# Attention projection in three reduced-precision products spread over the heads' blocks, separate rows for the attention shifts, and extra matmuls in the routing's gaps

## The chip, the cores and the metric

The kernel runs on one core of a Trainium2 chip. A core has five engines with their own instruction streams: TensorE (PE; its weight loads are listed apart as PEld), VectorE (DVE), ScalarE (ACT), GpSimd (POOL) and SyncE (SP, which here only issues DMAs). They meet by semaphores. The metric is the device time of one execution in microseconds; lower is better. Before the change, three runs took 1368.54, 1370.99 and 1371.25 us, median 1370.99 us.

## The reference

The input `x` is 2 x 2048 tokens of 256 channels. Three layers are applied, each on a layer norm of the running sum:

```python
def ffn(x, Ws, bs, W1, b1, W2, b2):          # 8 experts, 1024 hidden, 4096 tokens
    route_prob = softmax(xf @ Ws + bs).T      # 8 x 4096
    route_vals, routes = top_k(route_prob, 512)
    h = gelu(einsum('ekd,edf->ekf', xf[routes], W1) + b1[:, None, :])
    out = (einsum('ekf,efd->ekd', h, W2) + b2[:, None, :]) * route_vals[..., None]
    return zeros.at[routes].add(out)

def attn(x, W_qkv, b_qkv, W_proj, b_proj):    # 16 heads of 16, causal, 2048 tokens
    q, k, v = heads of (x @ W_qkv + b_qkv);  q, k = rope(q), rope(k)
    y = softmax(mask(q @ k.T / 4)) @ v
    return y @ W_proj + b_proj

x = x + 0.5 * ffn(layernorm(x));  x = x + attn(layernorm(x));  x = x + 0.5 * ffn(layernorm(x))
```

So each FFN picks for each expert the 512 tokens with the highest probability, works on them alone, and adds the results back by row.

## The kernel before

`macaron` runs `ffn`, `attend` and `ffn` one after the other. The order of the work is written out by hand: each engine's function is a program of its own, and a `wait_ge` on a semaphore holds everything behind it on that engine.

**The FFN** (`ffn`). Tokens are turned on PE, logits and softmax follow, and then the routing. The threshold of each expert is found digit by digit: 15 times (`DIGITS`), DVE counts how many probabilities reach each of three candidates (L743), PE sums the counts over partitions in a matmul of three columns (`same` is the stationary operand, L592), and DVE fixes the digit (L758 to L762). Then PE turns the thresholds (L595), and counts members and ranks (L602 to L611). For each expert DVE builds one-hot rows (`hot`, L801), PE compacts the chosen tokens into slot numbers in 32 small matmuls (L621) and one more (L628), POOL gathers the rows by indirect DMA, PE turns them (L636). The expert's products (`up`, `down`, L643 to L645) are each made of three products of values split into an upper and a rest part of type fp32r. Experts 0 and 1 are compacted before the first `up`; later ones between products.

**The attention's first part** (`attend`, up to L1496). Eight blocks `i` of 512 tokens are projected to q and k, rotated, split into two parts and stored to DRAM (`qk_dram`). For each block PE sums squares and products (`stats`, L1347), and ACT writes from them the block's shift rows, 16 rows of 512 (`shifts`, L1261), which SP stores (`m_dram`). The shift rows lie in two places of one tile, `mrow[64:80, i % 2]`, so `shifts(i)` first waits until the store of block `i - 2` has landed. Behind `shifts(7)` on ACT stands `upper(7)` (L1244), which waits for the landing of block 5's q and k, then the exponentials. POOL loads the rows of head group 0 (`first_rows`), for which PE's first scores wait.

**The attention's main part.** There are 8 groups `g` of four heads (`NG`), four blocks of 512 queries in each (`q`, 0 to 3), and for block `q` 4(q+1) key chunks of 128, one *step* each; `blk` is 4g + q. In a step PE makes the scores of two units of two heads (L1406), ACT takes the exponential (L1302) with three score buffers in PSUM, POOL masks the chunks on the diagonal (L1212), and PE makes the weighted sums of a step two earlier (`weighted`, L1422). The last eight steps of a block alternate narrower chunks on the diagonal with full ones; block 0 has only the four diagonal ones. At the end of a block DVE turns and scales the sums (`head_outputs`, L1557 to L1561) and, after the second group of a pair (g odd), turns the pair's outputs into `yo` (L1566).

Such a pair's block is projected in two *half rounds*, of two chunks of 128 tokens each (`project`, L1436, type f32). They stand behind the weighted sums of steps 2 and 4 of a host block: `hosts` puts them one block later (q = 3: two blocks later, so in block 1 of the next group). DVE adds each half round to `X` (L1604). When a block of tokens has all its heads, DVE makes its layer-norm statistics (L1572 to L1590) and, in the last group, the normalised rows (L1594). The last block's two half rounds come after everything.

## Time and profile before

The profiled execution took 1371.33 us, its span from the first to the last instruction is 1369.6 us.

| | us |
|---|---|
| profiled execution | 1371.33 |
| span | 1369.6 |
| PE busy / PEld busy | 1133.3 / 668.9 |
| ACT busy | 874.0 |
| DVE busy | 670.5 |
| POOL busy | 372.2 |
| mean granted TensorE clock | 0.905 |

Busy times are shares of a span made of stages with different limits, so they are read by stage. By the start times of its instructions the first FFN takes from 0 to about 324 us, the attention's first part to 496, its main part to 1058, the second FFN the rest. The rows below give start times from the span's start; a timeline row merges like instructions that follow one another, its second number is their whole length, and the bracket is the engine's idle time just before them with what ended it.

### The profile page before, as it was taken

What the parts mean: (1) busy time and instruction counts of PE and PEld (TensorE: products, weight loads), DVE (VectorE), ACT (ScalarE), POOL (GpSimd) and SP (SyncE); (2) the same over time, 40 slices, a digit from 0 to 9 for tenths busy, and PEclk for the clock granted to TensorE, in tenths of its full rate; (3) what the DMA queues carried; (4) which work ended last, traced back from release to release, by engine and by line L of the source; (5) the groups of instructions that cost most, each with busy time, mean ns of one, the idle gap of its engine ahead of it and who ended that gap; (6) DMA issues with size and microseconds to landing.
All of it is one profiled execution on the core that took longest, in us unless ns stands there. A gap on an engine that the chain in (4) does not pass through costs nothing. (4 is left out here: it accounts for less than half of the span.)

```text
span 1369.6 us, 20299 instructions
## 1 busy us (share of the span) xinstructions
PE 1133.3 (83%) x7616; PEld 668.9 (49%) x7616; DVE 670.5 (49%) x1510; ACT 874.0 (64%) x1164; POOL 372.2 (27%) x421
## 2 busy tenths in 40 slices
PE   3427999994579859999999999999996625999996
PEld 2225988984335413333333333333332414898895
DVE  5577777752578810321114221111254577777762
ACT  4503556551448659899999999999995211645642
POOL 0004566551100211312121212121210004456652
PEclk9756999997779969999999999999998755999998
DMA  6801354442535979514342425242131401445532
GB/s 232 307 0 45 110 138 112 121 78 54 166 118 192 180 208 190 75 20 55 40 63 32 59 36 65 30 64 31 49 137 58 160 0 31 114 103 139 128 80 25
DMA packets 81547, 131.67 MB, mean 96 GB/s; under 512 B 7208, under 2 KB 61192, under 8 KB 78088
## 3 DMA queue, kind: packets, MB, share of 16 engines
q1 hardware_dynamic: 68456, 110.36, 32.2%
q0 software_dynamic: 12992, 20.00, 8.4%
q8 instruction: 62, 1.02, 0.3%
q14 instruction: 37, 0.30, 0.1%
HBM read 88.06 MB, written 42.21 MB: 95 GB/s over the span
## 5 line engine op out<-in xcount | busy, mean ns | idle before, releaser
L1302 ACT ACTIVATE probs<-psum 128x1024 f32<-128x1024 f32 (+3 forms) x640 | 512.3, 963 | 37.5 <-PE psum L1406 35.5
L1422 PE MATMUL psum<-probs,v_ones 128*32 128x512 f32 (+3 forms) x2560 | 303.6, 546 | 3.1 <-POOL probs L1212 2.5
L1406 PE MATMUL psum<-q_rows,k_rows 49*128 49x512 f32 (+3 forms) x1280 | 244.0, 442 | 13.6 <-ACT probs L1302 10.6
L1406 PEld LDWEIGHTS psum<-q_rows,k_rows 49*128 49x128 f32 x1280 | 111.4, 186 | 264.8 <-ACT probs L1302 243.0
L1212 POOL TENSOR_SCALAR_AFFINE_SELECT probs<-probs 128x256 f32<-128x256 f32 x256 | 110.1, 436 | 471.8 <-ACT probs L1302 468.8
L411 POOL DMA_INDIRECT xg<-xn_dram,idx x64 | 119.6, 1868 | 309.1 <-DVE idx L815 294.4
L491 ACT ACTIVATE hT<-psum,b1T 128x512 f32<-128x512 f32 x128 | 88.1, 688 | 160.0 <-PE psum L645 159.9
L1557 DVE STREAM_TRANSPOSE o_turned<-psum 128x512 f32<-128x512 f32 x32 | 22.9, 716 | 299.9 <-PE psum L1422 299.9
L643 PE MATMUL psum<-weights_upper,hT_upper 128*128 128x256 f32 x512 | 145.5, 284 | 0.0
L644 PE MATMUL psum<-weights_rest,hT_upper 128*128 128x256 f32 x512 | 144.0, 281 | 0.0
L645 PE MATMUL psum<-weights_upper,hT_rest 128*128 128x256 f32 x512 | 143.9, 281 | 0.0
L825 DVE TENSOR_TENSOR hT_rest<-hT,hT_upper 128x512 fp32r<-128x512 f32 x128 | 86.0, 690 | 71.3 <-ACT hT_upper L486 70.1
L643 PE MATMUL psum<-xgT_upper,weights_upper 128*128 128x512 f32 x256 | 102.6, 401 | 6.1 <-DVE xgT_rest L820 6.1
L644 PE MATMUL psum<-xgT_rest,weights_upper 128*128 128x512 f32 x256 | 103.9, 406 | 0.0
L645 PE MATMUL psum<-xgT_upper,weights_rest 128*128 128x512 f32 x256 | 102.5, 400 | 0.0
L643 PEld LDWEIGHTS psum<-weights_upper,hT_upper 128*128 128x128 f32 x512 | 96.8, 189 | 2.0 <-DVE hT_rest L825 0.4
L644 PEld LDWEIGHTS psum<-weights_rest,hT_upper 128*128 128x128 f32 x512 | 96.5, 188 | 0.1
L645 PEld LDWEIGHTS psum<-weights_upper,hT_rest 128*128 128x128 f32 x512 | 96.2, 188 | 0.0
L1422 PEld LDWEIGHTS psum<-probs,v_ones 128*32 128x32 f32 x2560 | 51.1, 109 | 81.9 <-issue 62.2
L1325 PE MATMUL psum<-xnT,wqk 128*128 128x512 f32 x128 | 65.1, 661 | 18.6 <-ACT qk_biased L1238 18.0
L486 ACT CAST hT_upper<-hT 128x512 fp32r<-128x512 f32 x128 | 76.5, 611 | 0.0
L1604 DVE TENSOR_TENSOR X<-X,psum 128x512 f32<-128x512 f32 x32 | 22.0, 687 | 109.2 <-PE psum L1436 109.2
(195 smaller groups left out, 1481.5 us busy)
## 6 DMA issues: line engine op xcount, KB each, us to landing
room<-in_L_ffn_W_dram SPq DMA_DIRECT2D x32, 1024.0 KB, 5.8
qk_dram<-qk_parts SPq DMA_DIRECT2D x16, 1024.0 KB, 6.5
q_rows<-qk_dram SPq DMA_DIRECT2D x42, 256.0 KB
k_rows<-qk_dram SPq DMA_DIRECT2D x42, 256.0 KB
X<-in_L_attn_x_dram SPq DMA_DIRECT2D x8, 512.0 KB, 7.7
xn_dram<-room SPq DMA_DIRECT2D x4, 1024.0 KB, 4.3
x_dram<-X SPq DMA_DIRECT2D x1, 4096.0 KB, 16.8
X<-x_dram SPq DMA_DIRECT2D x8, 512.0 KB, 5.7
```

The source lines that it names most:

```text
L411: pool.indirect_dma_start(out=xg[:, e % 2, k, :], out_offset=None, in_=xn_dram, in_offset=bass.IndirectOffsetOnAxis(ap=idx[:, e % NIDX, k: ...
L486: act.copy(h_upper[:, f, :], hT[:, f, :]).then_inc(s["h_hi"], 1)
L491: act.activation(hT[:, f, :], hps[f % 3][:, :], ACT.Gelu_apprx_tanh, bias=b1T[:, e, f:f + 1]).then_inc(s["h_done"], 1)
L643: pe.matmul(out, a[0], b[0], start=first, stop=False)
L644: pe.matmul(out, a[0], b[1], start=False, stop=False)
L645: return pe.matmul(out, a[1], b[0], start=False, stop=last)
L825: dve.tensor_tensor(h_rest[:, f, :], hT[:, f, :], h_upper[:, f, :].bitcast(F32), ALU.subtract).then_inc(s["h_split"], 1)
L1212: pool.affine_select(blk, blk, [[0, 2], [1, P]], ALU.is_ge, 0.0, base=0, channel_multiplier=-1).then_inc(s["masked"], 1)
L1302: act.activation(pr_[:, n % RING_P, :, c0:BLK], src[:, n % RING_S, :, c0:BLK], ACT.Exp, scale=SCALE).then_inc(s["expd"], 1)
L1325: m = pe.matmul(qkp[t % 2][:, :], wqk[:, k, t, :], xT[:, i % 2, k, :], start=(k == 0), stop=(k == KC - 1))
L1406: m = pe.matmul(ps[2 * (n % RING_S) + tl][:, c0:BLK], kr[g % 2][rows, pr, kt * P:(kt + 1) * P], qr[g % 2][rows, pr, q * BLK + c0:(q + 1) * ...
L1422: m = pe.matmul(ps[6 + blk % 2][32 * j:32 * j + 32, c0:BLK], va[:, b * TC + kt, (h0 + j) * VW - HS * (g % 2):(h0 + j) * VW - HS * (g % 2) ...
```

## The change

Four edits. The projection works on `y_upper`, `y_rest`, `wproj_upper` and `wproj_rest` (type fp32r) in three products for each chunk of 128 tokens, and the chunks are jobs of their own, placed at the steps of `JOB_STEPS` in blocks 1 to 3 of every group (there are 60 of them; the last four come at the end, in four banks). `shifts(i)` writes to rows of its own for each pair of blocks. `keep_clock(n)` puts n matmuls of 512 columns (type f32, output never read) at five places of the routing. DVE splits the projection's weights once, and each pair's outputs each time.

```diff
+                spare = b2[:, 0:2, :].rearrange("p e c -> p (e c)")
+                def keep_clock(n):
+                    for _ in range(n):
+                        pe.matmul(ps[5][:, :], same[:, :], spare, start=True, stop=True)
...
                 m.then_inc(s["probs_turned"], 1)
+                keep_clock(1)
                 for i in range(DIGITS):
                     pe.wait_ge(s["counted"], START + i + 1)
                     pe.matmul(turn[1][:, 0:3], same[:, :], cnt[:, :], start=True, stop=True
                               ).then_inc(s["total_ready"], 1)
+                    if i + 1 < DIGITS:
+                        keep_clock(1)
...
                 m.then_inc(s["ranked"], 1)
+                keep_clock(2)
...
-                for e in range(2):
-                    compact(e)
-                    slot_values(e)
+                compact(0)
+                slot_values(0)
+                keep_clock(3)
+                compact(1)
+                slot_values(1)
                 turn_gathered(0)
+                keep_clock(2)
...
+JOB_STEPS = (((2, 6), (2, 6, 10), (2, 6, 10, 14)), ((2, 5), (2, 5, 8, 10), (2, 4, 7, 9, 12, 14)))
...
-    rounds = [(g, q, half) for g in range(1, NG, 2) for q in range(QB) for half in range(2)]
-    hosts = [min(g * QB + (q + 1 if q < QB - 1 else q + 2), NG * QB) for g, q, half in rounds]
+    jobs = [(g, q, c) for g in range(1, NG, 2) for q in range(QB) for c in range(CPB)]
+    places = {}
+    for g in range(NG):
+        for q in range(1, QB):
+            for t in JOB_STEPS[g == NG - 1][q - 1]:
+                n = len(places)
+                if n < len(jobs) and jobs[n][0] * QB + jobs[n][1] < g * QB + q:
+                    places[n] = (g * QB + q, first_step[g * QB + q] + t)
...
+    def region(n):
+        if n not in places:
+            return ps[n % CPB][:, 0:C]
+        return ps[7 - places[n][0] % 2][:, 0:C]
...
-                    act.wait_ge(m_stored[i % 2], START + 16 * (i // 2))
                     act.wait_ge(s["stats_ready"], START + i + 1)
-                    act.activation(mrow[64:64 + H, i % 2, :], statp[64:64 + H, :], ACT.Identity,
+                    act.activation(mrow[16 * (i - i % 2):16 * (i - i % 2) + H, i % 2, :], statp[64:64 + H, :], ACT.Identity,
...
-                    for c in range(2):
-                        at = (2 * half + c) * P
-                        m = pe.matmul(ps[6 + banks[n]][:, c * C:(c + 1) * C], yo[:, q % 2, at:at + P],
-                                      wp[:, g % GPB // 2, :], start=True, stop=True)
+                    rows, p = slice(c * P, (c + 1) * P), g % GPB // 2
+                    pe.matmul(region(n), y_upper[:, q, rows], wp_upper[:, p, :], start=True, stop=False)
+                    pe.matmul(region(n), y_upper[:, q, rows], wp_rest[:, p, :], start=False, stop=False)
+                    pe.matmul(region(n), y_rest[:, q, rows], wp_upper[:, p, :], start=False, stop=True
...
-                        dve.transpose(yo[:, r, :], pairs[:, q, :]).then_inc(s["yo_ready"], 1)
+                        dve.transpose(ot[:, :], pairs[:, q, :]).then_inc(s["y_turned"], 1)
+                        dve.tensor_copy(y_upper[:, q, :], ot[:, :]).then_inc(s["y_rounded"], 1)
+                        dve.tensor_tensor(y_rest[:, q, :], ot[:, :], y_upper[:, q, :].bitcast(F32), ALU.subtract
...
-                        dve.tensor_tensor(x, x, ps[6 + banks[n]][:, :], ALU.add).then_inc(s["added"], 1)
-                        if half == 1 and g % GPB == GPB - 1:
+                        dve.tensor_tensor(x, x, region(n), ALU.add).then_inc(s["added"], 1)
+                        if c == CPB - 1 and g % GPB == GPB - 1:
+                            dve.wait_ge(s["added"], START + n + 1)
                             statistics(g // GPB * QB + q)
...
+                    if blk == 1:
+                        dve.tensor_copy(wp_upper[:, :, :], wp[:, :, :]).then_inc(s["wproj_split"], 1)
+                        dve.tensor_tensor(wp_rest[:, :, :], wp[:, :, :], wp_upper[:, :, :].bitcast(F32), ALU.subtract
```

Three places show what is moved. The first is PE in the routing of either FFN, from the turned probabilities on. Before:

```order
L586 MATMUL psum<-consts,probs 128x128 x2
L592 MATMUL psum<-cnt,consts 128x3 x15
L595 MATMUL psum<-consts,spread 128x128
L602 MATMUL psum<-ones_bf,members 128x128 x4
L605 MATMUL psum<-members,before_bf 128x512
```

Now (line numbers are those of the changed kernel; `b<-` with 512 columns, L582, is `keep_clock`):

```order
L593 MATMUL psum<-consts,probs 128x128 x2
L582 MATMUL psum<-b_100,consts 128x512
L600 MATMUL psum<-cnt,consts 128x3
L582 MATMUL psum<-b_100,consts 128x512
L600 MATMUL psum<-cnt,consts 128x3
```

A wide matmul now stands ahead of each of the 15 three-column ones, so each of these waits for it too if it comes early.

The second is PE in block 1 of group 1, with the first projection. Scores are L1406 before and L1431 now, weighted sums L1422 and L1447, the projection L1436 and L1461 to L1463. Before:

```order
L1406 MATMUL psum<-q_rows,k_rows 128x256 x4
L1422 MATMUL psum<-probs_3668,v_ones 32x384 x4
L1436 MATMUL psum<-wproj,yo_3670 128x256 x2
L1406 MATMUL psum<-q_rows,k_rows 128x512 x4
L1422 MATMUL psum<-probs_3668,v_ones 32x512 x4
L1406 MATMUL psum<-q_rows,k_rows 128x128 x4
L1422 MATMUL psum<-probs_3668,v_ones 32x256 x4
L1436 MATMUL psum<-wproj,yo_3670 128x256 x2
```

Now:

```order
L1431 MATMUL psum<-q_rows,k_rows 128x256 x4
L1447 MATMUL psum<-probs_3690,v_ones 32x384 x4
L1461 MATMUL psum<-wproj_upper_3695,y_upper_3692 128x256
L1462 MATMUL psum<-wproj_rest_3696,y_upper_3692 128x256
L1463 MATMUL psum<-wproj_upper_3695,y_rest_3693 128x256
L1431 MATMUL psum<-q_rows,k_rows 128x512 x4
L1447 MATMUL psum<-probs_3690,v_ones 32x512 x4
L1431 MATMUL psum<-q_rows,k_rows 128x128 x4
L1447 MATMUL psum<-probs_3690,v_ones 32x256 x4
```

One chunk stands where two stood, and after step 4 (sums of 256 columns) none; the next job comes two steps later.

The third is PE at the end of the last group, from the sums of step 12 on. Before:

```order
L1422 MATMUL psum<-probs_3668,v_ones 32x256 x4
L1406 MATMUL psum<-q_rows,k_rows 128x512 x4
L1422 MATMUL psum<-probs_3668,v_ones 32x512 x4
L1422 MATMUL psum<-probs_3668,v_ones 32x128 x4
L1422 MATMUL psum<-probs_3668,v_ones 32x512 x4
L1436 MATMUL psum<-wproj,yo_3670 128x256 x4
```

Now:

```order
L1431 MATMUL psum<-q_rows,k_rows 128x512 x4
L1447 MATMUL psum<-probs_3690,v_ones 32x512 x4
L1447 MATMUL psum<-probs_3690,v_ones 32x128 x4
L1461 MATMUL psum<-wproj_upper_3695,y_upper_3692 128x256
L1462 MATMUL psum<-wproj_rest_3696,y_upper_3692 128x256
L1463 MATMUL psum<-wproj_upper_3695,y_rest_3693 128x256
L1447 MATMUL psum<-probs_3690,v_ones 32x512 x4
L1461 MATMUL psum<-wproj_upper_3695,y_upper_3692 128x256
```

The last chunk of block q = 2 (job 59) now stands right ahead of the last weighted sums; before, that block's projection was finished after step 4.

## Rows read from the trace of the kernel before

**Rows 1.** Groups of instructions, page: line, names, count | busy, mean ns | idle before, releaser.
```profile
L1302 ACT ACTIVATE probs<-psum 128x1024 f32<-128x1024 f32 (+3 forms) x640 | 512.3, 963 | 37.5 <-PE psum L1406 35.5
```
**Rows 2.** Timeline of ACT, block 1 of group 3: start, length, [idle before].
```profile
718.50 2.49 ACT L1302 ACTIVATE probs<-psum 128x1024 f32<-128x1024 f32 x4 [0.85 <-PE psum L1406]
722.16 11.11 ACT L1302 ACTIVATE probs<-psum 128x1024 f32<-128x1024 f32 x12 [1.16 <-PE psum L1406]
```
**Rows 3.** Waits of ACT from 725 to 773 us: total, times, longest.
```profile
ACT probs L1302 <- PE psum L1406: 2.2, 4, 0.9
```
**Rows 4.** Timeline of PE around the first half round of that block.
```profile
716.90 1.13 PE L1436 MATMUL psum<-wproj,yo 128*128 128x256 f32 x4
717.96 0.73 PE L1406 MATMUL psum<-q_rows,k_rows 49*128 49x512 f32 x4
718.62 1.06 PE L1422 MATMUL psum<-probs,v_ones 128*32 128x512 f32 x8
719.62 0.44 PE L1406 MATMUL psum<-q_rows,k_rows 49*128 49x128 f32 x4
```
**Rows 5.** Timeline of PE, group 2, two full steps one after the other.
```profile
689.50 1.06 PE L1422 MATMUL psum<-probs,v_ones 128*32 128x512 f32 x8
...
691.33 1.07 PE L1422 MATMUL psum<-probs,v_ones 128*32 128x512 f32 x8
```
**Rows 6.** Timeline of PE, first FFN, expert 0's second product (fp32r parts).
```profile
137.14 0.28 PE L645 MATMUL psum<-weights_upper,hT_rest 128*128 128x256 f32 x1
137.26 0.28 PE L643 MATMUL psum<-weights_upper,hT_upper 128*128 128x256 f32 x1
```
**Rows 7.** Timeline of ACT ahead of the attention's main part.
```profile
486.38 0.68 ACT L1261 ACTIVATE m_rows<-psum,offset 16x512 fp32r<-16x512 f32 x1 [13.68 <-DMA m_dram<-m_rows]
...
491.56 0.68 ACT L1261 ACTIVATE m_rows<-psum,offset 16x512 fp32r<-16x512 f32 x1 [2.57 <-DMA m_dram<-m_rows]
492.26 1.90 ACT L1244 CAST qk_parts<-rotated 128x2048 fp32r<-128x2048 f32 x1
494.18 1.28 ACT L1302 ACT_TABLE_LOAD   x1
...
497.36 3.35 ACT L1302 ACTIVATE probs<-psum 128x1024 f32<-128x1024 f32 x4 [1.89 <-PE psum L1406]
```
**Rows 8.** Timeline of PE in the same stretch.
```profile
476.05 0.40 PE L1347 MATMUL psum<-squares,heads_bf 128*32 128x512 bf16 x2
...
496.52 1.54 PE L1406 MATMUL psum<-q_rows,k_rows 49*128 49x512 f32 x6 [2.40 <-issue]
```
**Rows 9.** DMA issues, 458.9 to 459.6 and 460.8 to 462 us: KB each, us to landing.
```profile
qk_dram<-qk_parts SPq DMA_DIRECT2D x2, 1024.0 KB, 25.7
...
q_rows<-m_dram POOLq DMA_DIRECT2D x2, 16.0 KB, 21.5
```
**Rows 10.** DVE in the statistics and normalised rows of q = 2: stretch, busy.
```profile
1031.39:1038.05 6.66, 6.03 (x30) 1.00 0.01 1
```
**Rows 11.** Timeline of DVE at the attention's end.
```profile
1046.44 0.72 DVE L1557 STREAM_TRANSPOSE o_turned<-psum 128x512 f32<-128x512 f32 x1 [8.40 <-PE psum L1422]
...
1050.81 0.69 DVE L1604 TENSOR_TENSOR X<-X,psum 128x512 f32<-128x512 f32 x1 [0.18 <-PE psum L1436]
```
**Rows 12.** Groups of DVE, first routing (40 to 125 us): DVE's waits for the counts' sums.
```profile
L758 DVE SCALAR_TENSOR_TENSOR keep<-psum,consts 128x3 int32<-128x3 f32 x15 | 2.4, 161 | 8.2 <-PE psum L592 8.2
```
**Rows 13.** Timeline of PE, first FFN: turned probabilities, one digit, compactions of experts 0 and 2.
```profile
49.58 0.44 PE L586 MATMUL psum<-consts,probs 128*128 128x128 f32 x2 [3.05 <-DVE probs L732]
...
54.64 0.59 PE L592 MATMUL psum<-cnt,consts 128*128 128x3 f32 x2 [2.09 <-DVE junk L743]
...
101.62 1.88 PE L621 MATMUL psum<-hot,mv 128*20 128x128 bf16 x16 [0.25 <-DVE hot L801]
...
134.91 1.96 PE L621 MATMUL psum<-hot,mv 128*20 128x128 bf16 x32
```
**Rows 14.** PE from the first expert product on: stretch, busy (records), granted clock, DMA.
```profile
120.47:125.30 4.83, 4.83 (x12) 0.50 0.20 58
```

58 lines of the change are left out of this document (33 added, 25 removed).

## The prediction

> **What bounds the kernel now.** I read the page's groups first, then the timeline of each stage that the change touches, then the waits. Between 500 and 1046 us ScalarE's exponentials are the bound: 640 of them take 512.3 us, and the idle time before them, 37.5 us, is nearly all a wait for PE's scores [rows 1]. The reader is to see where it falls: in block 1 of a group right behind each half round of the projection, 0.85 and 1.16 us [rows 2], and in the two later blocks of a group with odd g 2.2 us more in four waits [rows 3]. PE is hardly freer than ScalarE. A full step costs it 0.66 us of scores and 1.00 us of weighted sums when nothing holds it (717.96 to 718.62 to 719.62) [rows 4], 1.66 us together, and the step's rhythm is 1.83 us where ScalarE leads [rows 5]: 0.17 us of slack in a step, less on the diagonal. Ahead of the main part ScalarE stands still for 13.68 and 2.57 us until stores of shift rows land [rows 7]. In both routings VectorE leads and waits at each digit for a tiny matmul [rows 12, 13], with PE's clock at 0.50 there and on into the first expert's products [rows 14]. At the attention's end a chain of DVE and PE steps decides alone [rows 11].
>
> **Shift rows in their own places.** It takes one wait off `shifts`. PE's sums for block 6 end at 476.45 [rows 8], so shifts(6) can run from 476.6 instead of 486.38. From there to shifts(7) took 5.18 us with its second wait in it (486.38 to 491.56), so shifts(7) comes by 481.8. From it to PE's first scores took 4.96 us (to 496.52) and to the first exponential's input 0.84 us more (497.36): 487.6 at the latest [rows 7, 8]. What is late next? Two DMAs and what is queued on ScalarE. Group 0's last rows were issued at about 461.4 and took 21.5 us, to 483; block 5's q and k, for which `upper(7)` waits, were issued from 459.05 on and took 25.7 us, to about 485.3 [rows 9]. Then 1.90 us of upper(7) and 1.28 us of table load stand ahead of the exponentials: 488.5. So the main part starts 8.9 us earlier. Ends: 8 (if that landing is as late as the shift rows' behind it, 486.3) and 9.9 us (if upper(7) didn't wait, PE's 487.5 decides).
>
> **Projection jobs.** A half round holds PE for 1.06 us (716.90 to 717.96) for two chunks [rows 4]. A job is three fp32r products of 256 columns, 0.12 us apart in a stream [rows 6]: 0.36 us. For changing between tile shapes I add 0.2 us, what a half round takes above its columns (eight passes of 256 columns at 2.4 GHz are 0.85 us). So a job is 0.56 us, two are 1.12 against 1.06: PE's work is not less. What changes is its lumps. Block 1: the first half round exposed 0.85 of its 1.06 us, so 0.2 was hidden; a job there exposes 0.35. The second came two steps later with nothing recovered and exposed all; now it comes four steps later, I take 0.25. That is 0.6 for 2.0 us, 1.4 us saved in each of 7 groups, 9.8. Later blocks of odd g: a job every four steps against 4 x 0.17 = 0.68 us of slack, less in the diagonal half; I leave 0.4 of the 2.2 us, 1.8 x 4 = 7.2 saved. Against it: even groups get five new jobs in later blocks (0.3 x 3 = 0.9), and group 7 ten instead of seven (1.0). Sum: 15.1 us saved. Ends: all 14.1 + 8.8 = 22.9 us gone, and nothing gained, since PE does as much as before. I stand nearer to the upper middle, since these waits follow the lumps and the group's blocks without a half round have none. DVE's added copy and subtraction lie in its idle time.
>
> **The end.** Before, the normalising of q = 2 of the last group was done at step 4 of the last block, and DVE idled 8.40 us ahead of the last turn [rows 10, 11]. Job 59, q = 2's last chunk, now stands right ahead of the last sums on PE, and its addition, statistics and rows stand ahead of the last `head_outputs` on DVE. The last sums take 1.07 us before 1046.4, so the job's addition ends at about 1045.7, and 6.66 us of statistics and rows [rows 10] keep DVE until 1052.4: the turn of 1046.44 comes 5.9 us later. The copy and the subtraction of 128x512 take 0.4 to 0.69 us each, the latter the length of the addition of that size [rows 11]: 1.2 together. PE has then idled nearly 10 us, and works at half clock: 512 columns took 4.83/12 = 0.40 us there [rows 14], so four jobs are 12 x 0.2 = 2.4 us with a shorter addition behind, about 0.6 us more than before. Sum: 7.7, taken as 8 us lost. Ends 5 and 9.
>
> **PE's gaps in the routing.** A `keep_clock` matmul has the columns and passes of a half round, so 0.85 to 1.06 us at full clock and 1.7 to 2.1 us at half; the gap between digits is 2.09 us [rows 4, 13]. It fits, at half clock barely; if it overran, each of the 14 digits of an FFN would come up to 0.2 us later. The gaps at the other places (4.7, 6.2 and 3.1 us by the same timeline) hold two, three and two. If the clock is at 1.00 throughout: DVE's waits for the sums, 8.2 us in 14 waits [rows 12], shrink by the share that scales. Two records with 128 columns took 0.44 us at full clock, two with 3 columns 0.59 us at half [rows 13]; between 0.15 and 0.3 us a digit, I take 0.2: 2.8 us. The last 16 compactions take 1.88 us at half and 1.96/2 = 0.98 at full clock [rows 13]: 0.9 x 2 = 1.8. Four more short waits (two slot matmuls, thresholds, ranks) at 0.2: 0.8. The first products: 4.83 us at half clock [rows 14] become some 2.6: 2.2 saved; from there PE is busy without a gap. Sum 7.6 us an FFN, 15.2 for both. Ends: 0 (clock unchanged, matmuls fit) less 2.8 an FFN if they overrun, and 9 an FFN.
>
> The Trainium skill weighs against the digits' part ("TensorE: Matmul & The Clock Gate", section "Single matmul latency"): a lone matmul takes (219 + N)/1.2 ns at the low clock and (398 + N)/2.4 at the high, so one of 3 columns goes from 185 to 167 ns; by that, a digit with two would gain 0.04 us, 0.5 us an FFN in place of 2.8. No row here has the pair at full clock.
>
> **Sum.** 1371.3 (profiled execution; 0.3 above the median of the runs) - 8.9 - 15.1 + 7.7 - 15.2 = 1339.8; against the median, 1340 us.
>
> **Rivals.**
> - *The clock stays at 0.50 among the digits* and rises only in the denser stretch from the three matmuls on. For: it was at 0.50 through all of that stretch before, with compactions of 1.88 us in it. Against: PE would be busy over 80% of a digit even at half clock. Only one compaction (0.9), 0.4 of small waits and the ramp (2.2) are gained, 3.5 an FFN: 8 us worse, 1348.
> - *Latency doesn't scale with the clock*: a digit's wait falls by hundredths only. For: most of the 0.59 us is not columns. Against: 0.44 for far more columns. 2.3 x 2 = 4.6 worse: 1345. The skill's rule above is this case.
> - *The start hardly moves*, since loads and stores land later when ScalarE runs ahead: for, DMA engines are the full resource there, with landings of 25.7 us; against, the two that matter are issued before anything moves. Half the gain is lost: 1344.
> - *All exposure gone*: 22.9 for 15.1, 1332.
> - *Slower than before: jobs exposed in full.* PE is nearly saturated, 60 jobs stand in it, and each adds a change of shape. They would have to expose (22.9 + 16.4)/60 = 0.65 us each for no gain at all, 16.4 being what the other terms leave. At 0.8 us (three weight loads unhidden in each): 48 - 22.9 = 25 us lost, 1371 - 16.4 + 25 = 1380. Against: it needs both a price above mine and no slack in any step.
>
> **How the numbers follow.** Chances: forecast 0.50 (own range 1333 to 1346), low clock 0.22, latency 0.08, start 0.07, all gone 0.08, slower 0.04, within 0.2% 0.01. The 80% range reaches from 1329 (all exposure gone, and 9 us an FFN) to 1353 (low clock together with a poorer projection). A measurement of this kernel tells 0.2%, 2.7 us, from no change: faster 0.95, same 0.01, slower 0.04.
>
> **What would show it.** First exponential near 488.5; ScalarE's waits for scores in block 1 near 0.6 us a group, near none in the later ones; DVE's last turn of weighted sums some 6 us behind the last sums, with statistics ahead of it; granted clock 1.00 from the digits on, a digit's rhythm of 2.48 for 2.68 us and the first products without a slow start. The prediction is wrong if the clock falls back among the digits, if ScalarE's waits follow the jobs to every block, or if upper(7) ends long after 487.

## The result, and the profile after

The changed kernel takes 1356.7 us (median of 4 runs, 1355.5 to 1357.2) against 1371.1 in the runs beside it: a ratio of 0.9897, 95% interval 0.988 to 0.9914. That is 14.4 us faster; 31.5 were forecast, and 1356.7 lies above the range. The profiled execution took 1357.23 us, its span is 1355.2.

Rows of the stretches of the changed kernel's trace (stretch, its length, busy time and instructions of PE, PE's weight loads, DVE, ACT and POOL, granted clock, DMA share, GB/s). Each stretch ends with an event that can be found in the timeline: the first expert product, the last one, the first exponential, the last weighted sums, the last normalised rows, and the same two products of the second network.

```profile
0.00:118.79 118.79, 76.67 (x269) 37.02 (x270) 76.26 (x309) 35.42 (x63) 10.63 (x11) 0.74 0.48 161
118.79:319.44 200.65, 200.65 (x1412) 180.68 (x1412) 141.14 (x205) 109.82 (x157) 111.78 (x57) 1.00 0.41 101
319.44:485.37 165.93, 108.00 (x380) 60.39 (x380) 112.26 (x184) 91.62 (x127) 15.35 (x33) 0.82 0.58 166
485.37:1026.67 541.30, 529.52 (x4014) 183.83 (x4014) 147.52 (x387) 512.56 (x640) 110.74 (x256) 0.98 0.40 67
1026.67:1046.00 19.33, 2.90 (x12) 2.64 (x12) 16.06 (x69) 0.00 (x0) 0.00 (x0) 0.64 0.16 54
1046.00:1142.48 96.48, 77.44 (x269) 38.57 (x270) 61.01 (x220) 14.93 (x21) 10.68 (x7) 0.63 0.20 73
1142.48:1343.12 200.64, 200.64 (x1412) 180.66 (x1412) 141.19 (x205) 109.84 (x157) 111.79 (x57) 1.00 0.41 101
```

Beside the same seven stretches of the trace before, in us:

| stretch | before | after | change | forecast |
|---|---|---|---|---|
| to the first expert product | 120.47 | 118.79 | -1.68 | -5.4 |
| expert products, first network | 202.84 | 200.65 | -2.19 | -2.2 |
| to the first exponential | 174.05 | 165.93 | -8.12 | -8.9 |
| exponentials and last sums | 549.02 | 541.30 | -7.72 | -15.1 |
| last sums to last rows | 11.70 | 19.33 | +7.63 | +7.7 |
| to the second network's first product | 96.57 | 96.48 | -0.09 | -5.4 |
| its expert products | 202.87 | 200.64 | -2.23 | -2.2 |
| sum | 1357.52 | 1343.12 | -14.40 | -31.5 |

Four lines came within 0.8 us of the forecast. The loss is in two places: the routings gave 1.8 us besides the products' start where 10.8 were forecast, and the stretch of the exponentials 7.7 for 15.1.

ScalarE's group of exponentials on the page, which answers to [rows 1], and the new group of fills:

```profile
L1327 ACT ACTIVATE probs<-psum 128x1024 f32<-128x1024 f32 (+3 forms) x640 | 512.6, 950 | 27.6 <-PE psum L1431 25.0
L582 PE MATMUL psum<-b,consts 128*128 128x512 f32 x88 | 82.1, 1052 | 0.0
```

The waits for scores fell from 35.5 to 25.0 us. The fills are two records each; their mean of 1052 ns is that of a low clock.

**The digits.** Timeline of PE in the changed kernel (start, length, [idle before]), one digit and its fill, which answers to [rows 13]:

```profile
54.04 0.58 PE L600 MATMUL psum<-cnt,consts 128*128 128x3 f32 x2 [0.17 <-DVE junk L757]
54.49 2.05 PE L582 MATMUL psum<-b,consts 128*128 128x512 f32 x2
56.72 0.59 PE L600 MATMUL psum<-cnt,consts 128*128 128x3 f32 x2 [0.17 <-DVE junk L757]
```

The stretch of all digits, and DVE's group of waits for their totals, which answers to [rows 12]:

```profile
51.40:89.50 38.10, 35.56 (x58) 13.42 (x58) 28.48 (x143) 4.73 (x4) 0.00 (x0) 0.50 0.39 137
```
```profile
L772 DVE SCALAR_TENSOR_TENSOR keep<-psum,consts 128x3 int32<-128x3 f32 x15 | 2.4, 162 | 8.1 <-PE psum L600 8.1
```

The fill fits its gap at half clock (2.05 of 2.09 us) and delays no digit. But the granted clock is 0.50 in the whole stretch though PE is busy in 35.56 of 38.10 us, the rhythm is 2.68 us as before, and DVE waits 8.1 us as before. The clock had fallen at 49.0 us, ahead of the digits, and first rises again at 96.8, amid the two fills behind the ranks.

**The start.** Timeline of ACT, which answers to [rows 7]:

```profile
475.80 0.68 ACT L1286 ACTIVATE m_rows<-psum,offset 16x512 fp32r<-16x512 f32 x1 [1.16 <-PE psum L1372]
...
482.15 1.90 ACT L1270 CAST qk_parts<-rotated 128x2048 fp32r<-128x2048 f32 x1 [5.67 <-DMA qk_dram<-qk_parts]
484.07 1.28 ACT L1327 ACT_TABLE_LOAD   x1
485.37 4.33 ACT L1327 ACTIVATE probs<-psum 128x1024 f32<-128x1024 f32 x6
490.95 0.66 ACT L1327 ACTIVATE probs<-psum 128x256 f32<-128x256 f32 x2 [1.26 <-PE psum L1431]
493.32 1.94 ACT L1327 ACTIVATE probs<-psum 128x1024 f32<-128x1024 f32 x2 [1.71 <-PE psum L1431]
```

Two stretches behind it, columns as above:

```profile
490.00:495.00 5.00, 5.00 (x30) 1.75 (x28) 0.00 (x0) 2.34 (x4) 0.93 (x3) 0.50 0.55 211
...
503.00:510.00 7.00, 6.72 (x60) 2.35 (x60) 0.00 (x0) 6.55 (x10) 1.58 (x4) 1.00 1.01 126
```

The wait for shift rows is gone and the q and k landing is next, as forecast. But PE then runs the first blocks at clock 0.50, without a gap, while ScalarE waits. The clock rises 17.6 us behind the first exponential; before it rose 6.8 us behind it.

**Jobs and waits.** Timeline of PE around one job, which answers to [rows 4]:

```profile
1022.50 0.39 PE L1461 MATMUL psum<-wproj_upper,y_upper 128*128 128x256 f32 x1
1022.73 0.28 PE L1462 MATMUL psum<-wproj_rest,y_upper 128*128 128x256 f32 x1
...
1022.85 0.29 PE L1463 MATMUL psum<-wproj_upper,y_rest 128*128 128x256 f32 x1
1023.06 0.73 PE L1431 MATMUL psum<-q_rows,k_rows 49*128 49x512 f32 x4
```

Timeline of ACT, the first two waits of group 3's block 1 and the only one of its block 2, which answers to [rows 2, 3]:

```profile
696.97 7.99 ACT L1327 ACTIVATE probs<-psum 128x1024 f32<-128x1024 f32 x10 [0.66 <-PE psum L1431]
705.31 7.28 ACT L1327 ACTIVATE probs<-psum 128x1024 f32<-128x1024 f32 x9 [0.34 <-PE psum L1431]
...
725.44 27.09 ACT L1327 ACTIVATE probs<-psum 128x1024 f32<-128x1024 f32 x32 [0.38 <-PE psum L1431]
```

A job takes 0.56 us (1022.50 to 1023.06). Block 1's 0.66 was there before; of the 2.0 us behind lumps 0.34 is left.

**The end.** Timeline of DVE and of PE's first closing job, which answers to [rows 10, 11]:

```profile
1025.59 0.42 DVE L1635 TENSOR_TENSOR X<-X,psum 128x256 f32<-128x256 f32 x1 [2.00 <-PE psum L1463]
...
1031.22 1.38 DVE L1626 TENSOR_SCALAR room<-X,mean,rstd 128x256 f32<-128x256 f32 x4
1032.52 0.71 DVE L1583 STREAM_TRANSPOSE o_turned<-psum 128x512 f32<-128x512 f32 x1
...
1035.22 0.69 DVE L1598 TENSOR_TENSOR y_rest<-o_turned,y_upper 128x512 fp32r<-128x512 f32 x1
1036.05 0.55 PE L1461 MATMUL psum<-wproj_upper,y_upper 128*128 128x256 f32 x1 [9.39 <-DVE y_rest L1598]
```

The last sums end at 1026.67 and the turn comes 5.85 us later, with q = 2's statistics and rows ahead of it.

### The profile page after: what moved, and what is told of

It is laid out like the page before. It is cut to its first block and busy times, and to the rows that moved or that the text cites. A ratio compares the mean times of both kernels' runs of the same rounds, so it can differ in the third digit from the quotient of the medians.

```text
span 1355.2 us, 20756 instructions
## 1 busy us (share of the span) xinstructions
PE 1195.8 (88%) x7768; PEld 683.8 (50%) x7768; DVE 696.2 (51%) x1576; ACT 874.2 (65%) x1164; POOL 372.9 (28%) x421
## 5 line engine op out<-in xcount | busy, mean ns | idle before, releaser
L1447 PE MATMUL psum<-probs,v_ones 128*32 128x512 f32 (+3 forms) x2560 | 306.7, 550 | 4.1 <-POOL probs L1238 2.5
L1431 PE MATMUL psum<-q_rows,k_rows 49*128 49x512 f32 (+3 forms) x1280 | 235.0, 435 | 12.1 <-ACT probs L1327 9.2
L1431 PEld LDWEIGHTS psum<-q_rows,k_rows 49*128 49x128 f32 x1280 | 108.7, 188 | 238.0 <-ACT probs L1327 214.1
L1635 DVE TENSOR_TENSOR X<-X,psum 128x256 f32<-128x256 f32 x64 | 26.9, 421 | 253.5 <-PE psum L1463 253.5
L656 PEld LDWEIGHTS psum<-weights_upper,hT_rest 128*128 128x128 f32 x512 | 96.2, 188 | 0.0
L1447 PEld LDWEIGHTS psum<-probs,v_ones 128*32 128x32 f32 x2560 | 51.0, 109 | 88.7 <-issue 68.7
L582 PE MATMUL psum<-b,consts 128*128 128x512 f32 x88 | 82.1, 1052 | 0.0
```

Source lines behind the costliest of these rows:

```text
L582: pe.matmul(ps[5][:, :], same[:, :], spare, start=True, stop=True)
L656: return pe.matmul(out, a[1], b[0], start=False, stop=last)
L1431: m = pe.matmul(ps[2 * (n % RING_S) + tl][:, c0:BLK], kr[g % 2][rows, pr, kt * P:(kt + 1) * P], qr[g % 2][rows, pr, q * BLK + c0:(q + 1) * ...
L1447: m = pe.matmul(ps[6 + blk % 2][32 * j:32 * j + 32, c0:BLK], va[:, b * TC + kt, (h0 + j) * VW - HS * (g % 2):(h0 + j) * VW - HS * (g % 2) ...
```

## The experiments

Each starts from the changed kernel unless the text says otherwise. A profile is one execution; where two kernels are compared by stretches, those are of one trace each, and medians stand beside them.

**No fills.** `for _ in range(n)` in `keep_clock` became `range(0)`.

> The changed kernel with no keep_clock matmul at all. Prices the fills. By stages of the two traces: in the first expert network the products start 1.68 us earlier and take 2.19 less, in the second the stretch up to the products is 0.07 us shorter and the products take 2.23 less, 6.2 us in all. Theory (the fills gave exactly this, since the clock stays at 0.50 among the digits with or without them): the digits' rhythm is 2.68 us as with fills, all four stretches go back to the values before the change, 1356.7 + 6.2 = 1362.9. Rival (the fills cost something among the digits, because each stands ahead of DVE's next total, and give it back later): the digits' stretch alone becomes shorter than with fills, by 0.1 to 0.3 us a digit, and the sum is 1357 to 1361.

1360.4 us (9 runs, 1355.1 to 1367.9), ratio 0.9924 (0.9902 to 0.9946): the fills are worth some 4 us by the medians. By stretches the products start at 119.54 us, take 202.95 and 202.65, and the digits' rhythm is 2.68. So the fills bring the products' quick start (2.3 and 2.0 us) and little else: 0.7 us gained ahead of the first products, 0.6 lost ahead of the second. The first theory holds for the clock and the rhythm, not for its sum (1362.9): 1360.4 lies among the rival's 1357 to 1361, but the digits did not become shorter, which was the rival's condition.

**Denser fills.** Two in a gap instead of one, and three more ahead of the search:

```diff
                 m.then_inc(s["lg_turned"], 1)
+                keep_clock(3)
 ...
                 m.then_inc(s["probs_turned"], 1)
-                keep_clock(1)
+                keep_clock(2)
 ...
                     if i + 1 < DIGITS:
-                        keep_clock(1)
+                        keep_clock(2)
```

> The changed kernel with three fills more ahead of the routing's threshold search, and two fills instead of one ahead of the first digit and between digits, so that PE has no gap even at clock 1.00 (two are 2.1 us, the gap is 2.09). In the changed kernel the clock was 0.50 in all digits though PE was busy in over 90% of them. Theory A (the clock stays up where PE has no gap, and a digit's wait for its total falls from 0.58 us by a third or so): granted clock 1.00 from the digits on, rhythm 2.40 to 2.55 us for 2.68, all compactions 1.05 us, from the digits to the products 3 to 6 us less in each expert network: 1345 to 1351. Theory B (the clock stays up, but the wait for a tiny matmul doesn't scale): rhythm 2.60 to 2.70, only the compaction of 1.88 and some small waits gain: 1353 to 1355. Rival C (the clock falls to 0.50 all the same): two fills take 4.1 us, each digit 2 us longer until it rises, up to 28 x 2 = 56 us lost: 1370 to 1413.

1347.8 us, ratio 0.9832 (0.9815 to 0.9848), 8.9 us faster than the changed kernel. Of this kernel the timeline of PE, then the stretch of the digits, then DVE's group of waits:

```profile
53.88 0.39 PE L600 MATMUL psum<-cnt,consts 128*128 128x3 f32 x2 [0.27 <-DVE junk L757]
54.13 1.96 PE L582 MATMUL psum<-b,consts 128*128 128x512 f32 x4
56.36 0.38 PE L600 MATMUL psum<-cnt,consts 128*128 128x3 f32 x2 [0.27 <-DVE junk L757]
```
```profile
51.40:86.70 35.30, 31.28 (x86) 12.92 (x86) 28.49 (x144) 5.03 (x4) 0.00 (x0) 1.00 0.44 150
```
```profile
L772 DVE SCALAR_TENSOR_TENSOR keep<-psum,consts 128x3 int32<-128x3 f32 x15 | 2.5, 168 | 5.3 <-PE psum L600 5.3
```

At 1.00 the pair takes 0.39 for 0.59 us, DVE waits 5.3 for 8.1, and 14 digits take 34.86 for 37.47: 2.49 us each, where the forecast had 2.48 for a clock that is up. The products come 2.8 us earlier in the first network, and the second network's stretch up to them is 4.6 us shorter (91.87 for 96.48). Theory A holds for the digits; between them and the first network's products the clock still fell three times (at 89.3, 96.2 and 106.4 us), where it was expected to stay up.

**Which fills do it.** In the first network three ahead and one between; in the second none ahead and two between (`keep_clock(1 if first else 2)`).

> The changed kernel with the fills of dense_digits parted: in the first expert network the three fills ahead of the search and two ahead of the first digit, but one between digits; in the second none ahead, but two between digits. Theory (what counts is that PE has no gap: one fill at clock 1.00 leaves half a digit idle, and the clock falls to 0.50 again; two fills bring it up from 0.50 too, at the price of 4.1 us a gap until it has risen): first network, clock back at 0.50 within the first digits, rhythm 2.68, products at 118.5 to 119.5; second network, the first three to six digits 4.7 us each, then 2.49, in sum 3 us lost to 5 us lost against the changed kernel's 37.5 us for 14 digits. Rival (a clock once up stays up with one fill): first network 2.49 a digit, products at 116. Second rival (from 0.50 it doesn't rise however dense): second network's 14 digits take 65 us.

1349.0 us (one run). Timeline of PE, three rows of the first network and two of the second:

```profile
56.41 1.10 PE L582 MATMUL psum<-b,consts 128*128 128x512 f32 x2
58.63 0.59 PE L601 MATMUL psum<-cnt,consts 128*128 128x3 f32 x2 [1.12 <-DVE junk L758]
59.08 2.05 PE L582 MATMUL psum<-b,consts 128*128 128x512 f32 x2
...
1067.99 3.76 PE L582 MATMUL psum<-b,consts 128*128 128x512 f32 x4
...
1071.83 2.21 PE L582 MATMUL psum<-b,consts 128*128 128x512 f32 x4
```

With one fill the clock held for three digits (rhythm 2.47), fell at 58.6, and stayed at 0.50 for the rest. In the second network it had fallen to 0.50 at 1065.5, PE then worked with no gap from 1067.5 on, and it was at 1.00 again from 1072.3. One slow digit of 4.0 us, not three to six, cost less than the rest gained: 14 digits took 36.2 for 37.5 us, where a loss was expected. So what was missing was work without gaps, not work ahead.

**The shift rows alone**, in the kernel before: the new places and the wait dropped, nothing else.

> The kernel before with the shift rows' own places alone. Theory (the start gained 8.1 us, and 3.3 of them were given back because PE's clock was still at 0.50 when the first blocks ran, PE busy in all of 490 to 503): from the expert network's last product to the first exponential 165.9 us instead of 174.0, and the first 20 steps (group 0, blocks 0 and 1) with about 4 us more of waits than before: 1371.1 - 8.1 + 3.3 = 1366.3. Rival (what was given back comes from the split of the projection's weights and DVE's new work, which this kernel does not have): 1371.1 - 8.1 = 1363.0, with first blocks as before.

1367.1 us (8 runs, 1362.4 to 1368.7), ratio 0.9965 (0.995 to 0.9979). The first exponential comes 165.95 us behind the last product, as in the changed kernel. Its profiled execution (1362.4) is the quickest: there the clock rose 7.2 us behind the first exponential and block 1 of group 0 took 13.2 us, not 16.5 (a block is timed here from the start of the last exponential of the block before to the start of its own last). The median is the theory's (1366.3), the profiled execution has the rival's time (1363.0), and its trace does not show the give-back; so this run alone does not decide between them. The split of the weights is cleared by another kernel that has it: in the run "Which fills do it", where the clock rose 6.4 us behind the first exponential, block 1 took 12.9 us.

**Fills at the start.** In PE's gaps between the last statistics and the first exponentials, by the same kind of matmul:

```diff
+                keep_clock(4)
                 stats(NB - 2)
+                keep_clock(2)
                 stats(NB - 1)
+                keep_clock(2)
 ...
                 m.then_inc(s["bounds_turned"], 1)
+                keep_clock(3)
 ...
                     scores(n)
+                    if n == RING_S - 1:
+                        keep_clock(4, 7)
```

> The changed kernel with fills (ident by projection weights, 512 columns) in PE's gaps between the last blocks' statistics and the first exponentials: 4 + 2 + 2 + 3, and 4 behind the first scores. In the traces so far the first 20 steps took 36.2 us where the clock rose 17.6 us behind the first exponential, 33.1 where it rose 9.3 behind. Theory (half clock is what the first blocks lose): clock 1.00 at the first exponential, blocks 0 and 1 and 2 of group 0 with under 0.3 us of waits after the first two steps, 3 us less than in the changed kernel, first exponential not over 0.5 us later: 1353 to 1354. Rival (loads and DVE's work set these waits, the clock only coincides): waits stay at 3 to 4 us, 1357.

1351.1 us, ratio 0.9859 (0.9841 to 0.9876), 5.6 us faster. Block 1 of group 0 takes 12.35 us for 16.54, with the clock at 1.00 from 492.7 on. But the clock was not up at the first exponential, as it was meant to be. Behind the three fills after the bounds PE began the scores 5.3 us later than it ran dry, with no wait shown, and the clock fell at 485.8; the four fills behind the first scores then ran at half clock:

```profile
486.11 1.54 PE L1442 MATMUL psum<-q_rows,k_rows 49*128 49x512 f32 x6 [5.31 <-issue]
487.58 6.20 PE L1395 MATMUL psum<-wproj,consts 128*128 128x512 f32 x8
```

So the first exponential came 1.6 us later, block 0 took 3.4 us longer, and group 0 ends at 555.1 us for 554.4 in the changed kernel: by these two traces the fills gave nothing net there. What the trace gains lies behind them, 2.8 us in block 1 of group 1 and 2.4 us in a stall of PE that is missing here (both told below). In the first combined kernel below, which leaves out the three fills behind the bounds, the start is as early as in the changed kernel (165.9 us) and group 0 takes 63.7 us for 69.0.

Over the fifteen traces of before, the changed kernel and all runs up to here and below but the combined ones, block 1 follows the clock: 16.1 to 16.6 us where it rose 16 to 18 us behind the first exponential, 15.2 to 15.4 at 14.6 and 15.1, 12.4 to 13.5 at 6 to 9. So it is shown that the low clock costs block 1 up to 4 us. It is not shown that the earlier start brings the low clock: of the thirteen traces with the early start and no fills ahead of it, seven have the clock up within 10 us. Why it rises sooner in one than in another is open.

**Lumps or parts.** Jobs in pairs at the half rounds' steps (`JOB_STEPS = (((2, 2, 4, 4), (), ()), ((2, 2, 4, 4),) * 3)`, by `g % 2`):

> The changed kernel with its 64 fp32r jobs two at a time at the places of the old half rounds (steps 2 and 4 of a block behind q = 0, 1, 2 of an odd group, and of the next group's block 1). It keeps the three products and drops the spreading. Theory (waits follow the lumps; a job costs PE 0.56 us, two 1.12 for 1.06 of a half round): ScalarE's waits go back to 2.7, 1.35 and 1.0 us in the blocks concerned, 11 us more than with single jobs from group 1 on, less 2.3 us if the stall in group 4's block 2 was an accident; the end is free of the 5.9 us, since the job of q = 2's last chunk is again at step 4: 1356.7 + 11 - 2.3 - 5.9 = 1359.5, or 1361.8 with the stall. Rival (three fp32r products overlap better with their neighbours than the fp32 ones, the gain is the type's): waits stay near those of the single jobs, 1349 to 1352.

1389.2 us, ratio 1.0125 (1.0102 to 1.0148), slower than before by 18 us and 30 off the theory. Block 1 takes 15.9 us for 14.5 before: by the code, a pair's second job waits until DVE has added the first, in the same bank (the repaired kernel below bears this out). Block 1 of group 7 took 22.4, with PE idle for 3.7 us ahead of a job. Repaired, with two halves of the bank and one wait for a pair:

> As jobs_in_pairs, but the two jobs of a pair write the two halves of a bank and DVE adds both behind the second, as with the old half rounds, so that the second job doesn't wait for the first one's addition. Groups 1 to 7 took 481.1 us before and 470.2 in the changed kernel (2.3 of them one stall of PE). Theory (the waits follow the lumps, and in jobs_in_pairs 0.7 us more came with each pair from that addition): block 1 waits 2.7 to 2.9 us, the later blocks of odd groups 1.4 and 1.1, groups 1 to 7 take 480 to 482 us, and the end is 5.9 us shorter than in the changed kernel: 1359 to 1361. Rival (three fp32r products in a lump overlap better than fp32 ones): groups 1 to 7 take 469 to 474 us, 1349 to 1352. Second rival (changing shape costs more in lumps): over 484 us.

1359.6 us, ratio 0.9907 (0.9888 to 0.9926), as the theory had it, with 14.2 us for block 1. And single jobs as plain products (`pe.matmul(region(n), yo[:, q, rows], wp[:, p, :], ...)`):

> The changed kernel with each job as one plain fp32 product of 256 columns, at the same 60 places; without the copy, the subtraction and the split of the weights. Keeps the spreading and drops the parts. A half round took PE 1.06 us for two chunks, so a job here costs 0.53 us against 0.56. Theory (spreading is the whole gain): groups 1 to 7 take 467 to 469 us, the last turn's chain is 1.2 us shorter, the four last projections about 0.2 longer: 1353 to 1354 where no stall falls. Rival (the parts matter: an fp32 product on its own costs over 0.8 us): 60 x 0.25 = 15 us more on PE, waits in every block with a job, groups 1 to 7 take over 476 us: 1362 or more.

1355.6 us, ratio 0.9894 (0.9868 to 0.992). Groups 1 to 7 by the timeline of ScalarE, one trace each, without group 1's block 1 (told below) and without stalls of PE (2.4 us in the changed kernel's trace, 2.4 and 0.7 in that of the fp32 jobs):

| us | half rounds or pairs | single jobs |
|---|---|---|
| fp32 | 462.7 (before; 462.7 in the shift rows' run) | 453.4 |
| three products of parts | 460.5 | 450.5 |

Spreading is worth 9 to 10 us, the parts 2 to 3.

**The stall.** In the changed kernel PE stands still for 1.56 us amid eight sums of one step, and the weight loads for longer; ScalarE's wait behind it is 2.3 us. The same kernel once more:

> The changed kernel once more, for a second trace of it. In the first, PE stood still for 2.3 us in the middle of group 4's block 2 with nothing shown that it waited for; other kernels of its kind had one such stall at other places (643 us, 646 us) or none. Theory (an accident of a run, as with a fetch of instructions): the stall is elsewhere or gone, groups 1 to 7 then take 467 to 468 us instead of 470.2, and the phase of the clock's rise behind the first exponential is again one of two, 7 to 9 or 14 to 18 us. Rival (it belongs to this program's place 776 us): it is there again.

1357.9 us. The row of the first trace and that of the second:

```profile
776.71 1.05 PE L1447 MATMUL psum<-probs,v_ones 128*32 128x512 f32 x2 [1.56 <-issue]
```
```profile
648.33 0.49 PE L1431 MATMUL psum<-q_rows,k_rows 49*128 49x512 f32 x2 [3.30 <-issue]
```

It is in block 2 of group 2, not of group 4, and longer. So it falls differently in two executions of one program, but not anywhere: the five traces whose main part has a stall of over 1.5 us have it in block 2 of group 2 (three) or of group 4 (two), and the thirteen others have none of that length. The timeline names nothing that PE waits for. The DMA packets of the same traces do point to something: they hold packets of 16 KB of the kind `instruction` (queue `q8`, 63 in the first trace), and in each of the five stalls one of these ended 1.6 to 1.8 us before PE went on, at 774.91 us for 776.71 in the first trace and at 646.53 for 648.33 in the second. Measured from the start of group 4's block 2, this packet ended 2 us earlier in the second trace, which has no stall there. In the run with fills at the start, too, one ended at 484.6 us, 1.5 us before PE began the scores. The Trainium skill ("Runtime: NRT & Kernel Launch", section "Instruction fetch mechanics") says that each engine's instructions come in blocks over a DMA queue of its own, mostly hidden. The traces agree as to the blocks of 16 KB and suggest that the stall is such a block that came late; no run moved one, so this is argued from the times alone, and what made it late is open.

**The last block's order.** Three tries with the last group's table, for an earlier job 59: last block (2, 4, 6, 7, 8, 10); then (1, 3, 5, 7, 9, 11) and (3, 6, 8, 10) for the last two; then (2, 4, 6, 9, 10, 12).

> The changed kernel with the last block's six jobs at steps 2, 4, 6, 7, 8, 10 instead of 2, 4, 7, 9, 12, 14, so that q = 2's last chunk, its addition, statistics and rows (6.66 us of DVE) are done ahead of the last sums. Theory (DVE's queue was what the end waited for): from the last sums to the last rows' end 13.4 to 13.6 us instead of 19.3, 5.9 us gained, less up to 0.7 us for three jobs in four steps: 1350.8 to 1351.5. Rival (the jobs' density in the last block costs ScalarE what DVE gives back): the last block's waits grow by over 2 us, 1353 to 1356.

> The changed kernel with the last group's jobs at steps (2, 5), (1, 3, 5, 7, 9, 11) and (3, 6, 8, 10) of its blocks 1, 2 and 3: all jobs of q = 1 with their statistics in block 2, the four of q = 2 early in block 3. In job59_early 5.9 us were expected and 4.7 came, and PE waited 2.00 us in the last block for an addition that stood behind q = 1's statistics, 2.3 us of ScalarE's time. Theory: that wait goes, the last block's waits fall from 3.9 to 1.2 to 1.8 us, the last sums to the last rows take 13.4 to 14.6 us; six jobs in block 2 cost it up to 1 us: 1348 to 1350. Rival (six jobs in 12 steps cost ScalarE over 2 us): 1350.5 to 1352.

> The changed kernel with the last block's jobs at steps 2, 4, 6, 9, 10, 12. In job59_early (2, 4, 6, 7, 8, 10) PE waited 2.0 us because the job at step 8 needs the addition of the one at step 7, which stood behind q = 1's statistics; in q2_jobs_first two such waits of 1.3 and 3.7 us came. Theory: with the third behind those statistics at step 9 there is no such wait; the last job's own statistics begin at step 12 and end 0.5 us or less behind the last sums: the last block 28.8 to 29.6 us, 13.4 to 14.8 us from the last sums to the last rows, 4.5 to 5.5 us gained: 1351 to 1352. Rival (three jobs within four steps cost ScalarE as much again): last block over 30.5 us, 1353 or more.

1350.1, 1356.6 and 1351.4 us (ratios 0.9833, 0.9899, 0.9871). From the last sums to the last rows all three take 14.6 to 16.9 us for 19.3. But the last block took 31.4, 34.4 and 29.4 us against 28.8: the tables of the first two put q = 1's statistics ahead of something in DVE's queue that a job waits for. In the first:

```profile
1013.30 0.41 DVE L1635 TENSOR_TENSOR X<-X,psum 128x256 f32<-128x256 f32 x1
...
1013.86 0.36 PE L1461 MATMUL psum<-wproj_upper,y_upper 128*128 128x256 f32 x1 [2.00 <-DVE X L1635]
```

The third has no such wait, but it misses its 13.4 to 14.8 us for the end: its job 59 is still so late that DVE turns 3.4 us behind the last sums (1.1 in the first, 5.85 in the changed kernel; from the turn on it is 13.5 us in all). Last block and end together gain 2.2 us in the first and 1.9 in the third; q2_jobs_first loses 2.5 over its last two blocks and the end, a miss. The medians differ by more, 6.6 and 5.3 us (beside the third the kernel before took 1369.8 us, not 1371.1); in these traces 3.0 and 3.6 of it is block 1 of group 0, on an earlier clock.

**The masks.** All four bias additions behind block 2 of group 0 (`if blk == 2: for a, b in QUARTERS`).

> The changed kernel with all four additions of the bias behind block 2 of group 0, instead of two there and two behind block 3. In every trace so far group 1's block 1 waits 3.8 to 6.3 us, its first 1.1 us aside: GpSimd's masks take 7.0 us for 7 while DVE's second pair of additions runs, PE waits 1.0 and 1.5 us for a mask, and its clock falls for 3.4 to 6.8 us. Theory (DVE's additions hold GpSimd's masks up): with the additions over by 545 us, 2 us ahead of the next mask, masks take 0.41 to 0.45 us each, the clock stays 1.00 and block 1 of group 1 takes 12.9 us instead of 16 to 17.3: 3 to 4.4 us gained, 1353. Rival (it is the turn of the first pair of heads, or a load, that PE waits for): nothing moves, 1357.

1349.4 us (one run), and block 1 of group 1 takes 12.92 us for 17.25; another 3.4 of the 7.3 us gained are again block 1 of group 0. Timelines of POOL, DVE and PE in the changed kernel, and of POOL in this one:

```profile
558.68 7.03 POOL L1238 TENSOR_SCALAR_AFFINE_SELECT probs<-probs 128x256 f32<-128x256 f32 x7 [0.30 <-ACT probs L1327]
...
559.40 4.78 DVE L1655 TENSOR_TENSOR X<-X,bias 128x2048 f32<-128x2048 f32 x2
...
564.96 0.65 PE L1447 MATMUL psum<-probs,v_ones 128*32 128x128 f32 x8 [1.46 <-POOL probs L1238]
```
```profile
555.54 2.18 POOL L1238 TENSOR_SCALAR_AFFINE_SELECT probs<-probs 128x256 f32<-128x256 f32 x5 [0.30 <-ACT probs L1327]
```

Masks take 1.0 us each beside the additions and 0.44 without; PE's waits of 1.00 and 1.46 us and its clock's fall at 564.4 go with them. The Trainium skill ("SBUF — State Buffer", section "Who interferes with whom") says that a DVE instruction with two SBUF inputs contends with a GpSimd instruction that reads SBUF; the rows agree, since `X` and `bias` both lie in SBUF and a mask reads and writes `probs` there.

**All together.** First the jobs of q2_jobs_first, the digits' fills with 4, 6 and 3 behind ranks, slot values and gathered tokens, and the start's fills without the three behind the bounds:

> The changed kernel with the last group's jobs as in q2_jobs_first, the fills of dense_digits and 4, 6 and 3 instead of 2, 3 and 2 fills behind the ranks, the first slot values and the first gathered tokens, and the start's fills without the three behind the bounds (behind those the scores came 5.3 us later). Theory (the parts add up): 1356.7 - 8.9 (dense_digits) - 1 (clock up through the compactions) - 5.6 to -7 (start_filled, its first exponential 1.5 us earlier) - 6.6 to -8 (end) = 1333 to 1335. Rival (fills behind the ranks overrun and delay the compactions, or the start's clock falls all the same): 1337 to 1342.

1346.0 us, ratio 0.9821 (0.9788 to 0.9855), where 1333 to 1335 were expected: the poor order of the last two blocks is in it (57.4 us for 49.9, against an end that is 4.8 us shorter), and so is the slow block 1 of group 1 (17.4 us, told above under the masks). Then with end_jobs' table, the early additions and four fills ahead of the last jobs:

> As combined, with the jobs of end_jobs, the additions of bias_early, and four fills ahead of the last four projections. Theory (the parts add up): combined's profiled execution 1344.2 - 5.2 (last two blocks, 57.4 us there against 49.9 with the changed kernel's jobs, less the end's shorter queue that it had already) - 4 (bias) - 0.8 (last projections at full clock) = 1334. Rival (one of them is given back, at the end above all): 1338 to 1342.

1340.2 us, ratio 0.9767 (0.9749 to 0.9785), 6 us short, by a collision that its own gain made:

```profile
533.12 9.11 DVE L1668 TENSOR_TENSOR X<-X,bias 128x2048 f32<-128x2048 f32 x4 [9.54 <-DMA X<-x_dram]
...
538.67 4.53 POOL L1238 TENSOR_SCALAR_AFFINE_SELECT probs<-probs 128x256 f32<-128x256 f32 x4 [14.83 <-ACT probs L1327]
```

Block 3 begins 5.7 us earlier than in the run with the early additions alone, the load of X for which the additions wait comes only 2.9 us earlier (533.1 for 536.0), and so they meet block 3's masks. With the second pair behind block 2 of group 1 (`if blk in (2, 6)`):

> combined_2 with the second pair of bias additions behind block 2 of group 1 (its X rows are wanted only from group 4 on) instead of behind block 2 of group 0. In combined_2 everything ran 4 us earlier, but the load of X that the additions wait for did not: DVE waited 9.5 us for it, added from 533.1 to 542.2 us, and four masks from 538.7 us took 4.5 us; PE stood 2.0 us for one, its clock fell at 543, and blocks 3 and 0 lost 4.4 and 2.9 us against other kernels. Theory (one pair, 4.5 us, is over by 537.7, ahead of the next mask; the second meets no mask): block 3 of group 0 takes 27.0 us, the next two 5.6 and 12.9, no half clock in the main part behind the start: 1340.2 - 7 = 1333. Rival (the load lands later still, or the second pair holds up the jobs' additions in group 1): 1336 to 1341.

1336.9 us (5 runs, 1335.3 to 1340.6), ratio 0.9762 (0.9744 to 0.978): 20 us faster than the changed kernel by the medians and 18.5 by the two ratios to the kernel before. Blocks 3 and 0 take 27.0 and 5.6 us again, as the theory had it; block 2 is 0.9 and 1.5 us longer in groups 4 and 5, and the median is 4 us above the theory's 1333. Rows of its stretches that answer to the first, fourth, fifth and sixth above:

```profile
0.00:114.59 114.59, 75.56 (x316) 38.22 (x318) 76.27 (x309) 35.51 (x63) 10.64 (x11) 0.99 0.49 167
...
481.44:1015.04 533.60, 522.79 (x4015) 182.79 (x4015) 148.94 (x401) 511.94 (x640) 107.80 (x256) 1.00 0.41 67
1015.04:1030.71 15.67, 5.29 (x20) 2.85 (x20) 13.68 (x55) 0.00 (x0) 0.00 (x0) 0.89 0.19 67
1030.71:1122.22 91.51, 73.26 (x316) 37.52 (x318) 61.01 (x219) 14.94 (x21) 10.69 (x7) 0.94 0.22 77
```

## Why the prediction was wrong

**PE's gaps in the routing: the step that failed.** "If the clock is at 1.00 throughout" was taken for the likeliest case, on the ground that "PE would be busy over 80% of a digit even at half clock". It was busy in 93% (35.56 of 38.10 us) and the clock stayed at 0.50. A high busy share was the wrong sign: gaps of 0.17 us were left in each digit, and in the run "Which fills do it" the clock rose where PE had none. Nor would one fill have kept a clock that was up: it then leaves 1.12 us of each digit empty, and the clock fell after three. The rival of the low clock, with 0.22, is what came: 8 us worse by its working, 9.0 us in the table (10.8 forecast for the two routings, 1.8 measured). The sizes of the step were sound: with the clock really up a digit takes 2.49 us (2.48 forecast), and the products' start gained 2.2 us in each network, as forecast, because fills stand right ahead of it.

**Latency.** The rival that it doesn't scale fell: DVE's wait for the tiny pair went from 0.58 to 0.38 us, 0.2 as taken. The Trainium skill ("TensorE: Matmul & The Clock Gate", section "Single matmul latency") has (219 + N)/1.2 against (398 + N)/2.4 ns for a single bf16 matmul, 18 ns less for 3 columns, and two such would give 0.04 us. The pair here is fp32, each of its two records took 0.10 us less and each weight load 0.12 us less; the measurement decides.

**Projection jobs: right in kind, 4.1 us too much.** The job's price was met exactly (0.56 us), and block 1 gave 1.57 us a group where 1.4 was forecast. The term that was mis-sized is the later blocks, 5.3 us in the sum and 2.8 by the traces (without the stall): 0.4 us was left for two of them in an odd group, and 0.8 stays (0.4 a block above the 0.08 of a block without a job). Even groups' new jobs cost 0.42 for 0.3, and the last group's two later blocks got 0.66 us longer in place of 0.8 shorter. Without the stall groups 1 to 7 give 13.4 us, with it 11.0, for 15.1. Its own sign of being wrong, waits that follow the jobs to every block, came in part. That spreading, more than the type, is the gain is shown by the four-way table (9 to 10 us against 2 to 3).

**The start: 8.1 us of 8.9, and 3.3 given back.** What came next was named rightly, the landing of q and k. What the sum lacked is PE's clock under the first blocks, which had fallen at 472.3 and rose at 503.0, 17.6 us behind the first exponential (6.8 before). At half clock PE, not ScalarE, sets the pace, and group 0 took 68.99 us for 65.74. Where fills held the clock up without delaying the scores it took 63.7. Part of this is chance of the execution: other traces with the same early start have the clock up after 6 to 9 us.

**The end: right, 7.6 for 7.7 us.** The turn is 5.85 us late (5.9), copy and subtraction take 1.12 (1.2), and PE's jobs ran at half clock.

Together: 9.0 in the routings, 3.3 in group 0, 2.4 for the stall, 1.7 in the jobs and 0.8 at the start are 17.2 us; 17.1 are missing.

## What to carry to other kernels

- Size a filler for the clock that it is to bring, and read the granted clock of the stretch in the trace, not PE's busy share: one fill filled its gap at half clock and left half of it empty at full; two in each gap lifted the clock and kept it.
- Before a stage is started earlier, look at the clock that it will start on, and at the loads and the neighbours' work that don't move with it: two fifths of the start's gain went to the low clock in the trace, and 7 us of one experiment to a load that did not move.
- Single small jobs at even distances cost ScalarE less than lumps of the same work, as long as no job waits for an addition that stands behind a long chain in DVE's queue.

## What was not expected of the hardware

- The clock stayed at 0.50 through 38 us with PE busy in 93% of them, gaps of 0.17 us in each digit; with no gap from 1067.5 on it was at 1.00 from 1072.3. At 1.00 it was kept through digits with gaps of 0.27 us, and with gaps of 1.12 us it held for three digits only.
- A tiny fp32 matmul of 3 columns took 0.36 us at 0.50 and 0.26 at 1.00, its weight load 0.31 and 0.19.
- In five of eighteen traces PE stood still for 1.6 to 3.3 us in the midst of a step, all in block 2 of group 2 or 4, each time until 1.6 to 1.8 us after the end of a 16 KB instruction packet.
- A mask of GpSimd took 1.0 us for 0.41 beside DVE's additions with two inputs in SBUF, and by way of one late mask PE's clock fell.
